# An audio transformer block with routed experts: earlier work at both edges of its two stages, and expert groups of two sizes

**Profiler page.** How to read it: one execution, slowest core, us unless ns; L and a number is a source line. 1 busy time by engine, 2 the same in 40 slices (tenths; PEclk the granted TensorE clock), 3 DMA queues, 4 the chain that set the end, 5 groups by cost and what they waited for, 6 DMA issues and landing times. The chain is left out here.

```text
span 5827.5 us, 109798 instructions
## 1 busy us (share of the span) xinstructions
PE 5695.0 (98%) x32259; PEld 5030.8 (86%) x32259; DVE 4158.4 (71%) x9591; ACT 3372.5 (58%) x6260; POOL 2001.2 (34%) x1711
## 2 busy tenths in 40 slices
PE   5999999999999999999999997999999999999999
PEld 4888888888888888888888885899999999999998
DVE  3777777777777777777777775676777677667675
ACT  4666666666666666666666663555555555555554
POOL 1333333333333333333333332333333333333333
PEclk8999999999999999999999998999999999999999
DMA  2111111111111111111111111777777777777762
GB/s 74 45 49 48 44 48 49 44 48 49 44 47 50 44 46 50 45 46 50 45 45 50 46 45 45 190 190 188 184 187 189 185 188 188 190 185 186 188 167 80
DMA packets 363663, 565.45 MB, mean 97 GB/s; under 512 B 92898, under 2 KB 187106, under 8 KB 363492
## 3 DMA queue, kind: packets, MB, share of 16 engines
q1 hardware_dynamic: 294276, 433.22, 24.9%
q0 software_dynamic: 69344, 131.70, 11.4%
HBM read 438.14 MB, written 138.42 MB: 99 GB/s over the span
## 5 line engine op out<-in xcount | busy, mean ns | idle before, releaser
L1435 POOL DMA_INDIRECT out_dram<-res,goal x273 | 483.9, 1773 | 1135.8 <-DMA entries<-routed_entries 476.2
L945 POOL TENSOR_TENSOR vT_low<-vT_full,vT_high 128x500 fp32r<-128x500 f32 x128 | 162.6, 1271 | 1576.5 <-ACT vT_high L691 1576.5
L624 ACT ACTIVATE e<-ps,negmax 128x512 f32<-128x512 f32 x512 | 350.6, 687 | 427.4 <-PE ps L437 416.0
L1182 PE MATMUL ps<-rT_hi,up_hi 128*128 128x384 f32 x2548 | 552.2, 338 | 6.5 <-DVE rT_lo L1345 6.5
L1182 PE MATMUL ps<-rT_lo,up_hi 128*128 128x384 f32 x2548 | 551.6, 338 | 0.0
L1182 PE MATMUL ps<-rT_hi,up_lo 128*128 128x384 f32 x2548 | 551.4, 338 | 0.0
L1275 ACT ACTIVATE uT_hi<-egb 128x384 fp32r<-128x384 f32 x364 | 191.4, 526 | 572.0 <-DVE egb L1364 523.6
L966 POOL DMA_INDIRECT routed_entries<-entry,slot x256 | 320.3, 1251 | 468.4 <-DVE slot L906 425.9
L1182 PEld LDWEIGHTS ps<-rT_hi,up_hi 128*128 128x128 f32 x2548 | 457.2, 188 | 14.3 <-issue 6.8
L1182 PEld LDWEIGHTS ps<-rT_lo,up_hi 128*128 128x128 f32 x2548 | 456.1, 188 | 0.0
L1182 PEld LDWEIGHTS ps<-rT_hi,up_lo 128*128 128x128 f32 x2548 | 456.1, 188 | 0.0
(11 more groups left out here) (220 smaller groups left out, 14993.9 us busy)
## 6 DMA issues: line engine op xcount, KB each, us to landing
raw<-in_L_ffn_w SPq DMA_DIRECT2D x182, 768.0 KB, 5.1
X<-in_x SPq DMA_DIRECT2D x128, 750.0 KB
raw<-in_L_ffn_w SPq DMA_DIRECT2D x91, 896.0 KB
raw<-in_L_ffn_w SPq DMA_DIRECT2D x273, 128.0 KB, 5.4
normed_rows<-y SPq DMA_DIRECT2D x128, 250.0 KB
out_dram<-h SPq DMA_DIRECT2D x128, 250.0 KB
rows<-normed_rows,entries POOLq DMA_INDIRECT x273, 4.0
out_dram<-res,goal POOLq DMA_INDIRECT x273
```

The lines of the kernel that those rows point to most:

```text
L624: nc.scalar.activation(e[:, i, :], ps[:, (i + 1) % 2, :], ACT.Exp, bias=negmax[:, i:i + 1], accum_out=total[:, i:i + 1]).then_inc(e_sb.sem, 1)
L1182: ins = nc.tensor.matmul(ps[:, bank, 0:GROUP], w[a][:, k, col:col + P], rT[b][:, k, :], start=(k == 0 and i == 0), stop=(k == KC - 1 and i ...
L1435: nc.gpsimd.indirect_dma_start(out, bass.IndirectOffsetOnAxis(ap=goal[group[1] % 2][:, i:i + 1], axis=0), res[i][:], None, bounds_check=la ...
```

**Timings so far.**

| | before |
|---|---|
| median of three executions | 5829.84 us |
| profiled execution, its own time | 5829.3 us |
| its span in the trace | 5827.5 us |
| busy: matrix engine (PE) | 5695.0 us, 98% |
| busy: vector engine (DVE) | 4158.4 us, 71% |
| busy: scalar engine (ACT) | 3372.5 us, 58% |
| busy: GpSimd (POOL) | 2001.2 us, 34% |
| granted clock of PE, mean of the span | 0.991 |

**Computes.**

```python
# x: (128, 375, 512) float32, C = 125 channels, 16,000 tokens of 512; E = 8 experts, HID = 448, TOPK = 2
q, k, v = jnp.split(qkv, 3, axis=1)
weight = jax.nn.softmax(jnp.einsum('bct,bcs->bts', q * scale, k * scale), axis=-1)
h = jnp.einsum('bts,bcs->bct', weight, v)
...
h = h + _L0_attn_ref(_layernorm(h, axis=-1), Wq, Wk, Wv, Wo)   # 8 heads of 64, 2 KV heads, rotary, tanh cap of 50
...
scores = jax.nn.softmax((xf @ gate_w).astype(jnp.float32), axis=-1)
_, sel = jax.lax.top_k(scores + expert_bias[None, :], TOPK)
...
routed_in = xf[token_idx] * top_scores_sorted[:, None]
h = jax.nn.silu(jax.lax.ragged_dot(routed_in, w1, counts)) * jax.lax.ragged_dot(routed_in, w3, counts)
routed_out = jax.lax.ragged_dot(h, w2, counts)
out = jax.nn.silu(xf @ sw1) * (xf @ sw3) @ sw2
out = out.at[token_idx].add(routed_out)
```

**Modification.** Three parts are changed together. In the first block, the first batch is loaded ahead of the weights, and scaled and split there; each weight has a semaphore of its own and is turned or split when it has landed; clearing the table of entries is awaited only ahead of the first scatter. Between tower and experts, the table arithmetic moves to the end of the vector engine's program in the tower's block; there too the first group's weights (expert 0) and entries are loaded, and its rows gathered, into buffers that are now allocated ahead of the tower or share the tower's; the first group splits its weights ahead of scaling its rows. Last, the 91 groups of three tiles become 83 of three and, behind them, 8 of two, each of the latter with 256 rows, 265 tiles in all where there were 273. The tables give each expert its groups of both kinds, and turn two groups of three into three of two where groups of two would be left over. The eleven groups from number 80 on stand outside of the loop, where five stood outside of it at both ends together.

```diff
...
     CAP = -(-TOKENS // GROUP) * GROUP + GROUP
     ENTRY = 2
     NOWHERE = 1 << 22
-    NG = (2 * TOKENS - E) // GROUP + E
-    assert NG % 2 == 1
+    TILES = (2 * TOKENS - E) // P + E
+    TRIPLES, PAIRS = (TILES - E) // 3, E
+    NG = TRIPLES + PAIRS
+    assert GROUP_TILES == 3 and TRIPLES % 2 == 1
+    assert all((TILES - some) // 3 - 2 * ((PAIRS - some) // 3) <= TRIPLES for some in range(E + 1))
     STEPS_IN, STEPS_OUT = 6, 5
...
+        early = sbuf("early", [P, 2 * KC * HID])
+        weights_raw = sbuf("weights_raw", [P, KC, D])
...
-        X = [sbuf(f"X{p}", [P, 3, D], F32, tower) for p in range(2)]
+        X = [early[:, p * 3 * D:(p + 1) * 3 * D].rearrange("p (a d) -> p a d", a=3) for p in range(2)]
+        xn = early[:, 6 * D:7 * D]
...
-            jobs = [(raw_q[:, j, :], wqkv, P * j) for j in range(KC)]
-            jobs += [(raw_k[:, :], wqkv, NH * HD), (raw_v[:, :], wqkv, QK)]
-            jobs += [(raw_o[:, j, :], woT, P * j) for j in range(KC)]
-            direct = [(raw_1, w1g), (raw_3, w3s), (raw_2, w2s)]
+            jobs = [(raw_q[:, j, :], wqkv, P * j, q_in, 32) for j in range(KC)]
+            jobs += [(raw_k[:, :], wqkv, NH * HD, kv_in, 32), (raw_v[:, :], wqkv, QK, kv_in, 32)]
+            jobs += [(raw_o[:, j, :], woT, P * j, o_in, 16) for j in range(KC)]
+            direct = [(raw_1, w1g, w1_in, 32), (raw_3, w3s, w3_in, 16), (raw_2, w2s, w2_in, 48)]
...
+                    sp.dma_start(X[0][0:C, :, :],
+                                 x[0].rearrange("(a c) d -> c a d", a=3)).then_inc(x_in.of((0, 0)), 16)
+                    for g in range(NKV):
+                        sp.dma_start(raw_q[g * HD:(g + 1) * HD, :, :],
+                                     wq[g * G * HD:(g + 1) * G * HD, :].rearrange("(j p) d -> p j d", p=HD)
+                                     ).then_inc(q_in, 16)
+                    sp.dma_start(raw_k[:, :], wk).then_inc(kv_in, 16)
...
                     sp.wait_ge(s_empty, 2)
-
-                    load(routed.rearrange("(p n) c -> p n c", p=P), empty[:, :, :])
-                    load(bias_t[:, :], expert_bias.rearrange("(o e) -> o e", o=1).to_broadcast([P, E]))
-                    assert n_loads[0] == N_LOADS
-                    sp.wait_ge(s_raw, 16 * N_LOADS)
+                    sp.dma_start(routed.rearrange("(p r n) c -> p r n c", p=P, n=BLANK),
+                                 blank[:, None, :, :].to_broadcast([P, REGIONS // P // BLANK, BLANK, ENTRY])
+                                 ).then_inc(blanked, 16)
+                    sp.wait_ge(small_in, 48)
...
+                    pool.wait_ge(qk_hi.sem, qk_hi.at((0, 0)))
+                    nc.gpsimd.tensor_tensor(out=qk_low[0:C, :, :], in0=X[0][0:C, 0:2, :],
+                                            in1=qk_high[0][0:C, :, :].bitcast(F32),
+                                            op=ALU.subtract).then_inc(qk_lo.sem, 1)
...
-                    pe.wait_ge(s_raw, 16 * N_LOADS)
                     pe.wait_ge(s_const2, 2)
-                    for n, (src, _, _) in enumerate(jobs):
+                    for n, (src, _, _, src_in, landed) in enumerate(jobs):
+                        pe.wait_ge(src_in, landed)
...
+                    act.wait_ge(x_in.of((0, 0)), x_in.at((0, 0)))
+                    nc.scalar.activation(X[0][0:C, 0:2, :], X[0][0:C, 0:2, :], ACT.Copy,
+                                         scale=QS).then_inc(x_scaled.sem, 1)
+                    act.wait_ge(x_scaled.sem, x_scaled.at((0, 0)))
+                    nc.scalar.activation(qk_high[0][0:C, :, :], X[0][0:C, 0:2, :], ACT.Copy).then_inc(qk_hi.sem, 1)
...
-                    act.wait_ge(s_raw, 16 * N_LOADS)
-                    for raw, w in direct:
+                    for raw, w, src_in, landed in direct:
+                        act.wait_ge(src_in, landed)
...
+                def first_weights():
+
+                    sp.wait_ge(xT_ps.sem, xT_ps.at((0, NB - 1)))
+                    sp.dma_start(raws[0][:], w1[0].rearrange("(k p) h -> p k h", p=P)).then_inc(w_in[0].of((0, 0)), 16)
+                    third = w3[0].rearrange("(k p) h -> p k h", p=P)
+                    sp.dma_start(raws[1][:, :, 0:TAIL], third[:, :, 3 * P:HID]).then_inc(w_in[1].of((0, 0)), 16)
+                    sp.dma_start(raws[1][:, :, TAIL:HID], third[:, :, 0:3 * P]).then_inc(w_in[1].of((0, 0)), 16)
+                    sp.dma_start(raws[2][:, 0:3, :],
+                                 w2[0, 0:3 * P, :].rearrange("(k p) h -> p k h", p=P)).then_inc(w_in[2].of((0, 0)), 16)
+                    for side in range(2):
+                        sp.dma_start(raws[2][side * TAIL:(side + 1) * TAIL, 3, :],
+                                     w2[0, 3 * P:HID, :]).then_inc(w_in[2].of((0, 0)), 16)
+
                 def step(t, has, n):
                     f, g = back(t, 2), back(t, 3)
-                    if n == 0:
-                        load(t)
+                    if n == NB:
+                        first_weights()
                     if has(-1):
                         load(back(t, -1))
...
                 each_step(sp, step)
                 for b in ((0, NB - 2), (0, NB - 1)):
+                    sp.wait_ge(y_out.of(b), y_out.at(b))
+                    sp.wait_ge(scattered.of(b), scattered.at(b))
+                sp.dma_start(entries[0][:], routed[0:GROUP, :].rearrange(
+                    "(p i) c -> p i c", p=P)).then_inc(entries_in.of((0, 0)), 16)
...
+                triples, pairs = kinds[:, 0, 0:E], kinds[:, 1, 0:E]
+                then(nc.vector.tensor_tensor(tiles_f[:], base[0:1, :], first_row[:], ALU.subtract))
+                then(nc.vector.tensor_scalar(tiles_f[:], tiles_f[:], float(P - 1), None, ALU.add))
+                whole_part(whole_i[:], tiles_f[:], tiles_f[:], None, P.bit_length() - 1)
+                whole_part(whole_i[:], triples, tiles_f[:], ONE_THIRD, THIRD)
+
+                then(nc.vector.scalar_tensor_tensor(tiles_f[:], triples, -3.0, tiles_f[:], ALU.mult, ALU.add))
+                then(nc.vector.tensor_scalar(pairs, tiles_f[:], 0.5, None, ALU.is_gt))
+
+                then(nc.vector.tensor_reduce(spare[:], pairs, AX.X, ALU.add))
+                then(nc.vector.tensor_scalar(spare[:], spare[:], -1.0, float(PAIRS), ALU.mult, ALU.add))
+                whole_part(spare_i[:], spare[:], spare[:], ONE_THIRD, THIRD)
+
+                whole_part(whole_i[:], whole[:], triples, None, 1)
+                then(nc.vector.tensor_copy(sums[0][:, 0, E:2 * E], whole[:]))
+                upto = running(1)
+                then(nc.vector.tensor_scalar(upto[:, 0, E:2 * E], upto[:, 0, E:2 * E], spare[:, 0:1], None, ALU.min))
+                then(nc.vector.tensor_tensor(whole[:], upto[:, 0, E:2 * E], upto[:, 0, E - 1:2 * E - 1], ALU.subtract))
+                then(nc.vector.scalar_tensor_tensor(triples, whole[:], -2.0, triples, ALU.mult, ALU.add))
+                then(nc.vector.scalar_tensor_tensor(pairs, whole[:], 3.0, pairs, ALU.mult, ALU.add))
...
-                    pool.wait_ge(scattered.of(b), scattered.at(b))
+                pool.wait_ge(entries_in.of((0, 0)), 16)
+                for i in range(T):
+                    nc.gpsimd.indirect_dma_start(
+                        rows[i][:], None, normed, bass.IndirectOffsetOnAxis(
+                            ap=entries[0][:, i, 0:1].bitcast(I32), axis=0),
+                        bounds_check=pool.to_reg(TOKENS - 1), oob_is_err=False).then_inc(rows_in[i], 16)
...
+            def size(group):
+
+                j, off = group
+                return 2 if isinstance(j, int) and off >= TRIPLES else T
+
             def tile_of(group, i):
 
                 j, off = group
+                if isinstance(j, int) and off > TRIPLES:
+                    return (0, T * TRIPLES + 2 * (off - TRIPLES) + i)
                 return (T * j, T * off + i)
+
+            def last_of(group):
+                return tile_of(group, size(group) - 1)
+
+            def earlier(group, i):
+
+                group = back(group, 1)
+                while size(group) <= i:
+                    group = back(group, 1)
+                return tile_of(group, i)
...
-                with eng.Fori(1, (NG - 3) // 2) as j:
+                with eng.Fori(1, (TRIPLES - 3) // 2) as j:
                     work((j, 0), False, 2)
                     work((j, 1), False, 2)
-                work((0, NG - 3), False, 2)
-                work((0, NG - 2), False, 1)
-                work((0, NG - 1), False, 0)
+                for n in range(TRIPLES - 3, NG):
+                    work((0, n), False, min(2, NG - 1 - n))
...
                     def work(group, first, left):
                         if first:
-                            fetch_entries(group)
-                            fetch_weights(group)
                             fetch_entries(back(group, -1))
...
                     def up(group, bank, col):
 
                         w = W13[group[1] % 2]
+                        n = P * size(group)
```

(107 more changed lines are left out.)

215 lines of the change are left out of this document (98 added, 117 removed).

**Effect.** New time over old: 0.9843, so faster.

| | time (median) | ratio to before, 95% interval |
|---|---|---|
| before, beside the change | 5831.26 us | |
| changed kernel | 5740.68 us | 0.9843 [0.9826, 0.9860] |

The account below looks back on a forecast made before the run. PE was taken to bound the experts' stage, and latency alone the start and the stretch between tower and experts. Gains of 28 + 17 + 54 = 99 us gave 5731 us, range 5713 to 5757 us.

Parts of the forecast that it names:

- the start: First block: with loads awaited singly and the first batch split meanwhile, first scores near 31 us, 28 us gone.
- Between tower and experts: From last slots to first expert product: 26 us instead of 43.5 us, table block and weight wait gone, 17 us gone.
- the groups of two: Experts' stage, eight groups with a third fewer rows: 17 us each instead of 23.75 us, 54 us gone.
- The strongest way to lose: Eleven groups outside the loop stall on serial weight transfers and unprefetched code: 36 us for each of eight, 5883 us; slower 0.02.

**Why the prediction was right in the sum, and wrong in three of its terms.**

The prediction was 5731 us, 5713 to 5757 us, by 28 us at the start, 17 us between the stages and 54 us in the groups; measured were 5740.68 us and 90.6 us of gain instead of 99. Its direction and its range held. The terms held worse, and misses hid each other: the start gave 11 us less than forecast and the groups of two with their end 12 us less, while the groups of three, of which nothing was forecast, gave 16.55 us. That is luck. Without those 16.55 us the time would have been 5757 us, at the upper end of the range.

**The main cause** is the eight groups of two tiles. The last eight groups took 188.4 us before and 142.4 us after, 46.0 us of the 90.7 us between the spans; 4.0 us go back at the end. With the edges kept and all 91 groups of three, the kernel took 5778.38 us, 37.7 us more than the changed one; its last eight groups took 187.0 us, so 1.4 of the 46.0 us belong to the new addresses of buffers. The two edges follow with 18.75 us (between tower and experts) and 16.9 us (start), and the addresses with about 14 us in the groups of three.

**Between tower and experts (forecast 17 us, measured 18.75 us): right.** From the last slots to the first expert product it was forecast to take 26 us, with scatter, entries and gather in the chain and the table and the weights out of it, and took 24.7 us instead of 43.5 us. The table's arithmetic now runs beside the last scatters, entries and gathers, as the timeline of the kernel after shows:

```profile
3597.45 1.19 POOL L1114 DMA_INDIRECT routed_entries<-entry,slot  x1 [0.30 <-issue]
3600.61 0.37 SPq L481 DMA_DIRECT2D entries<-routed_entries  x1
3603.14 1.05 POOL L1121 DMA_INDIRECT rows<-normed_rows,entries  x1 [4.51 <-DMA entries<-routed_entries]
...
3605.81 1.00 POOL L1121 DMA_INDIRECT rows<-normed_rows,entries  x1 [0.30 <-issue]
...
3609.11 0.20 DVE L1055 CAST group_row<-row_f 1x91 int32<-1x91 f32 x1
3611.17 3.29 ACT L1338 ACTIVATE up_hi<-early 128x1792 fp32r<-128x1792 f32 x2 [21.68 <-PEq L433]
...
3614.36 1.93 ACT L1348 ACTIVATE rows<-rows,entries 128x512 f32<-128x512 f32 x3
```

Weights and rows have landed in time: neither split nor scaling waits for a load. The table (3609.11 us) does not end the block either. In the kernel with 91 groups of three and the new edges its arithmetic is shorter and was done at 3604.5 us, 4.8 us earlier, and yet the first split came at 3610.45 us, only 0.7 us earlier, and the whole stretch was 0.3 us shorter (24.4 us). In both, the next block starts 5.1 to 5.4 us behind the last gather of rows, as the chain of the forecast has it.

**The start (forecast 28 us, measured 16.9 us): the wrong step was the arrival of the query weights.** I let the first block end near 31 us, which needs them at 8 to 9 us. They came at 20.86 us. With them loaded ahead of the first batch they came at 8.75 us, the first scores at 35.39 us instead of 42.91 us, and the time fell to 5733.26 us; with the later loads held back they still came at 19.80 us. So the batch's load ahead of them holds them up, and not the loads behind them. That kernel stays 4.4 us above my 31 us: its scalar engine waits 2.6 us for the shared expert's weights and spends 2.1 us on the batch, which it scales and splits only behind the turned weights.

The load of one batch alone kept 0.32 of the DMA engines busy in the kernel before, at 121 GB/s. The Trainium skill, "DMA: Bandwidth & Descriptors", section "Why a DMA increments its semaphore by 16 and not by 1", says that a DMA runs on the largest number of engines up to 16 that divides the slowest dimension of both its sides; for 125 partitions that is 5. By that rule a batch's load takes 5/16 = 0.31 of the engines, and the trace's 0.32 agrees. The Trainium skill, "DMA: Bandwidth & Descriptors", section "Queues, rings and completion order", says that each engine takes descriptors in ring order; by that rule, weights issued behind the batch wait for it on these five engines, and the 12.1 us between the two orders agree in their sign.

Five lagging engines do not explain the size, though. A batch of 768 kB at 121 GB/s takes 6.3 us by itself (an estimate from the two figures), half of the delay. And while the batch and the weights behind it were under way, with the later loads held back, the DMA share was 1.09 at 165 GB/s (6 to 9 us), against 1.05 at 380 GB/s for weights alone in the kernel before: all engines were busy, and slow. Only from 18 to 21 us did the share fall to 0.42, near that of a batch's load alone. That the order costs 12.1 us is shown; why the engines move so little meanwhile stays open.

**The groups of two (forecast 54 us, measured 46.0 us, 42.0 us with the longer end): the pace was mis-sized.** I took 17 us for a group, a little above PE's 15.8 us and the DMA's 15 us; they took 17.83 to 18.73 us. PE's own work in the first one is 10.0 us for the up products, 1.0 us for turning rows and 5.2 us for the down products, 16.3 us. To that comes an idle stretch of 1.56 us, from the order of the vector engine's work: its split of the next weights (2.02 us) stands ahead of the gate that the down products need. In a group of three the gate had slack enough to hide it: there PE was busy for all of 60 us. In the longer groups up to 0.75 us more comes ahead of an up product: there the copy of a result had waited for an add into the output to land. With the split behind the gate, four groups fell to 16.0 to 17.2 us, but three rose to 20 us, held by these adds, which wait for one another (two took 20 us); the whole gain was 7.7 us. No engine waited for a load of weights, which I had nearly tied with PE, in the groups of two of the changed kernel.

**The end (not forecast, +4.0 us).** The empty groups used to be the last; now groups with real rows are. The last two adds in the timeline of the kernel before, and then after:

```profile
5815.36 1.55 POOL L1435 DMA_INDIRECT out_dram<-res,goal  x1 [1.91 <-DMA out_dram<-res,goal]
5818.86 1.55 POOL L1435 DMA_INDIRECT out_dram<-res,goal  x1 [1.95 <-issue]
```

```profile
5719.72 1.56 POOL L1529 DMA_INDIRECT out_dram<-res,goal  x1 [6.86 <-DVE res L1476]
5724.80 1.56 POOL L1529 DMA_INDIRECT out_dram<-res,goal  x1 [3.52 <-issue]
```

The distance of two adds grew from 3.50 to 5.08 us, and the time from the issue of the last one to the end from 8.6 to 12.0 us. The kernel with 91 groups of three and the new edges ended as before, 14.2 us after its last matmul.

**The groups of three (forecast unchanged, measured -16.55 us): a term that the prediction lacked.** They start every 23.57 us instead of every 23.75 us, 81 times 0.174 us = 14.1 us. Of the rest, 1.9 us are a first group that met PE at a granted clock of 1.00 instead of 0.93 (23.65 us instead of 25.5 us), and 0.6 us the last of them (23.14 us), which turns two tiles for the next group and not three. The 1.9 us are not sure to stay: in three of the experiments with the new edges the first group took 25.0 to 26.5 us. PE's instructions and waits in them are the same. With nothing but buffers of the kernel before moved to the addresses of the changed one, a group took 23.57 us and the time fell from 5830.06 to 5812.93 us. A shift by 32 bytes left 23.73 us. So the addresses do it; by which mechanism stays open.

**The tower (+3.5 us)** takes 3551.9 us instead of 3548.5 us between first scores and last slots. It took 3549.9 to 3552.0 us in the experiments with the new edges, and 3547.7 to 3548.5 us in the two with the old ones; why was not tried.

The strongest way to lose that I named, stalls of the eleven groups outside of the loop (5883 us), did not come: no group of two exceeded 18.73 us.

**What to carry to other kernels.**

When groups are made smaller, list for the small group not only each engine's sum but its order: a fixed piece of work that hid behind long products (here a 2 us split ahead of a gate, or a chain of adds that wait for one another) becomes the pace. At a kernel's start, issue first what the first engine in the chain needs: here one load that kept 0.32 of the DMA engines busy cost the weights behind it 12 us, and nothing that shows where it stood behind them. And when a kernel's buffers move, measure an untouched stage as well: what it gains or loses may belong to the placement, and not to the idea.

**What the runs showed of the hardware that was not expected.**

- The same 384-column matmuls took 175.5 or 173.4 ns each, by the SBUF addresses of their operands and neighbours alone; the kernel became 17.1 us faster, and 15.3 us of the 16.3 us between the profiled executions lie in its 91 groups. The products of 512 columns and the transposes did not change: from the end of the up products to the next group it is 9.0 us in both.
- A load of one batch over 125 partitions moved 121 GB/s at a DMA share of 0.32, and delayed the query weights issued behind it by 12 us. While both were under way the DMA engines moved 165 GB/s at a share of 1.09, where weights alone moved 380 GB/s at 1.05.
- Indirect adds of 128 real rows that follow one another came 10 us apart (two in 20 us) in the groups of two with the split moved, while weights and rows were also being loaded. In groups of three under the same loads they came 5.6 to 10.7 us apart, three in 23.57 us. It was 5.1 us at the end of the changed kernel, behind the last loads, and 3.5 us with empty rows at the end of the kernel before.
